# Gate and node scores computed in the attention stages, a decoder of four layers on one Trainium2 core

## The chip, the cores and the metric

The kernel runs on one core of one Trainium2 chip. A core has TensorE (PE, matrix products and transposes into PSUM), VectorE (DVE), ScalarE (ACT), GpSimd (POOL) and SyncE (SP), which here issues most transfers; each works through its own queue in order, and semaphores are the only ties between them. The metric is the device time of one execution in microseconds (us).

## The reference

2048 tokens of width 256 (8 sequences of 256, or 4 blocks of 512) go through four layers. Each layer adds to the tokens an attention of their normalised form, times a gate, then a feed-forward part, again times a gate:

```python
x = x + tanh(g_xattn[i]) * attention_i(layernorm(x), ctx, ...)
x = x + tanh(g_ffn[i])   * ffn_i(layernorm(x), ...)
```

- layer 0: causal attention of 16 heads; eight experts, each token to its two best by `logits = xf @ Wg`, and one shared expert for all;
- layer 1: attention of 16 heads; four experts, each token to its best by `x @ Wg + bg`;
- layer 2: an attention without softmax, so linear, with a layer norm behind it; three trees of depth 4 (queries, keys, values). A tree has 15 nodes, and `score = xf . node_w[cur] + node_b[cur]` sends a token left or right down to one of 16 leaves, each a small two-layer network; then a softmax attention over the three results;
- layer 3: an attention with padding and an expert for all tokens.

## The kernel before

Nine stages follow each other, with a barrier of all engines between them: set-up, heads of layer 0, experts 0, heads of layer 1, experts 1 (`phase_resident`), linear attention, trees, padded attention, last. The tokens stay in SBUF as `x_tok`. The last step of every attention is the layer norm and its transpose into `xnT` (features on partitions), which the next stage multiplies.

**Heads (`phase_heads`).** 8 batches of 256 tokens go through a pipeline written out in units, 8 to a batch. `AT` says at which unit of a batch a kind of work stands in every engine's queue: key and query projections (K, Q), transposed negated maxima (NMT, L781), values, sums (AV), transposes to tokens and back (TOK, BACK), output (WO) and the layer norm's transposes (LNT, L835 by way of the helper L310). Banks 4 to 7 of PSUM are given out in turn to all kinds but S, TOK and WO, so a product waits until ScalarE has emptied the bank four before (`a_ready`). GpSimd writes the normalised rows of a batch to `xs` (L563), TensorE transposes them, ScalarE copies them to `xnT` (L314).

**Experts (`phase_experts`, `phase_resident`).** They open with the gate scores: `xnT` as stationary matrix against 8 or 4 columns of `gatew` for 16 tiles of tokens (L1389, L1894); then TensorE turns `xnT` back into token rows (L1398, L1903), ScalarE copies these to `x_rows`, and SyncE stores them to the tensor `xg`. VectorE in a chain of small steps (each waits for the last by `link`) finds the expert of each token, TensorE counts (L1405, L1910), VectorE derives places and one-hot tables (to L1150, L1720), TensorE folds these into the table of rows per step (L1412, L1917). Beside this chain TensorE runs the shared expert (up L1420, down L1429), in the second case key and value products of the linear attention (L1927) and their head products (L1940). Then a ring of steps gathers 128 rows of `xg` each, applies an expert and scatters the result.

**Linear attention (`phase_linear`).** Four blocks of 512. TensorE per block: queries (L2126), context (L2133), output (L2141), then the transposes of the block before (`norm_T`, L310) into banks 7 and 6. VectorE per block: addition (L2102), a norm, the update of `x_tok`, a second norm, and its result into `xs4`. GpSimd adds rows ahead (L2036, L2039) and makes the power of each norm (L269).

**Trees (`phase_trees`).** They open with the node scores for 45 columns (L2637) into banks 4 and 5 and transposes back (L2650) into `x_row`; VectorE adds the bias (L2350) and walks the trees to the leaf, TensorE counts (L2655), VectorE computes the rows (to L2405), GpSimd scatters the token rows of each tree by 16 indirect transfers (L2527), SyncE loads them step by step (L2489). Ahead of that chain ScalarE and VectorE split the leaf biases into three bf16 parts (L2546 to L2550), SyncE places two of them (L2483). Beside it TensorE makes key and value projections for layer 3 (L2671, L2678).

## Time and profile before

| | us |
|---|---|
| median of three runs | 1660.34 (1660.16 to 1661.23) |
| the profiled execution | 1667.07 |
| its span, first to last instruction | 1665.3 |
| TensorE busy in the span | 1450.9 (87%) |
| VectorE, ScalarE, GpSimd busy | 682.7, 634.1, 485.5 |
| mean granted clock of TensorE | 0.915 |

The span is cut by the barriers, so a stage's time is set by the engine that ends it last, and stages add up. Heads of layer 0 run until 268, experts 0 until about 704, heads 1 until 910, experts 1 until 1149, the linear attention until 1225, the trees until 1466. In a timeline row the columns are start and length in us, engine, line, operation, output and inputs, shape of one and number of instructions; the brackets hold the idle time in front and what ended it. "issue" is idle time that no semaphore explains. PEclk 0.50 is 1.2 GHz, 1.00 is 2.4 GHz.

### The profile page before, as it was taken

Reading aid. Unit: us, or ns where it says so; the run is one execution under the profiler, and the core shown is the slowest. Engines: PE = TensorE matmul, PEld = TensorE weight load, DVE = VectorE, ACT = ScalarE, POOL = GpSimd, SP = SyncE. Lnnn points to the kernel's source line nnn. Section 1 sums busy time; section 2 is a strip of 40 time slices with the busy share of each in tenths; the row PEclk is TensorE's granted clock in tenths of the full one; section 3 lists DMA queues with packets and bytes.
Section 4 is the critical chain, followed back from the end, with each engine's and each line's share of the span. In section 5 each row is a group of like instructions: output and inputs, shape, how many; then the busy total and the mean of one; then the engine's idle time right before and its main releaser. Section 6 shows DMA issues by size and latency. Waiting matters only on the chain. (4 is left out here: it accounts for less than half of the span.)

```text
span 1665.3 us, 29521 instructions
## 1 busy us (share of the span) xinstructions
PE 1450.9 (87%) x9881; PEld 1171.4 (70%) x9882; DVE 682.7 (41%) x1865; ACT 634.1 (38%) x1415; POOL 485.5 (29%) x545
## 2 busy tenths in 40 slices
PE   4999997999999999799997989975668898877598
PEld 3466676689999996457775889963466787645487
DVE  3345542510000005356762410017863553649576
ACT  2244451234444442136563334431233444323352
POOL 2444551012222220132322012213406635121330
PEclk7899996999999999869998899996869999978799
DMA  5800003635656653000001836540033976010000
GB/s 169 253 2 2 2 2 110 198 114 205 199 192 206 203 177 117 0 1 2 2 2 34 261 102 200 192 138 17 1 126 123 289 227 190 15 51 1 1 25 25
DMA packets 111835, 173.73 MB, mean 104 GB/s; under 512 B 20315, under 2 KB 88557, under 8 KB 111225
## 3 DMA queue, kind: packets, MB, share of 16 engines
q1 hardware_dynamic: 101567, 144.26, 27.3%
q0 software_dynamic: 10176, 28.24, 4.7%
q8 instruction: 58, 0.95, 0.2%
q14 instruction: 34, 0.28, 0.1%
HBM read 133.06 MB, written 39.35 MB: 104 GB/s over the span
## 5 line engine op out<-in xcount | busy, mean ns | idle before, releaser
L682 DVE TENSOR_REDUCE nmax<-ps 128x2 f32<-128x512 f32 (+1 forms) x256 | 145.6, 617 | 129.7 <-PE ps L860 79.9
L1355 ACT ACTIVATE kT<-ps,b_sb 128x128 f32<-128x128 f32 x312 | 114.5, 367 | 155.9 <-PE ps L1472 134.7
L642 ACT ACTIVATE wbuf<-ps 128x512 f32<-128x512 f32 (+1 forms) x256 | 123.7, 542 | 95.0 <-PE ps L883 93.9
L1472 PEld LDWEIGHTS ps<-qT,wbuf 128*128 128x128 f32 x1248 | 145.4, 192 | 3.9 <-issue 1.9
L1472 PE MATMUL ps<-qT,wbuf 128*128 128x128 f32 x1248 | 145.7, 275 | 1.7 <-issue 1.7
L1482 PE MATMUL ps<-L0f_second,kT 128*128 x624 | 141.2, 380 | 0.0
L269 POOL TENSOR_TENSOR sm<-sm,mhalf 128x4 f32<-128x4 f32 (+1 forms) x40 | 43.8, 1094 | 317.2 <-DVE sm L264 317.2
L1482 PEld LDWEIGHTS ps<-L0f_second,kT 128*128 128x128 f32 x624 | 115.8, 191 | 13.8
L314 ACT ACTIVATE xnT<-ps 128x512 f32<-128x512 f32 (+1 forms) x64 | 37.1, 596 | 195.6 <-PE ps L310 93.4
L883 PE MATMUL ps<-nmT_r,sel_r 32*128 32x256 f32 (+1 forms) x512 | 109.4, 429 | 0.0
L1302 POOL DMA_INDIRECT qT<-expert_rows,rowt x39 | 38.0, 974 | 158.9 <-PE ps L1461 106.5
L1868 ACT ACTIVATE kT<-ps,b_sb 128x128 f32<-128x128 f32 x152 | 55.6, 367 | 73.4 <-PE ps L1959 63.4
L542 POOL TENSOR_SCALAR hbuf<-kT,sel 128x512 f32<-128x512 f32 x32 | 49.5, 1562 | 94.1 <-ACT kT L593 94.1
L850 PE MATMUL ps<-hbuf,qT 32*128 32x512 f32 (+1 forms) x256 | 70.9, 675 | 4.2 <-POOL hbuf L542 2.6
L1959 PEld LDWEIGHTS ps<-qT,wbuf 128*128 128x128 f32 x608 | 72.6, 196 | 2.4 <-ACT qT L1862 1.5
L1959 PE MATMUL ps<-qT,wbuf 128*128 128x128 f32 x608 | 72.9, 280 | 1.1 <-ACT qT L1862 1.1
L879 PE MATMUL ps<-qT,hbuf 32*128 32x256 f32 (+1 forms) x512 | 73.1, 385 | 0.0
L552 POOL TENSOR_SCALAR_AFFINE_SELECT wbuf<-wbuf 128x256 f32<-128x256 f32 x128 | 50.2, 411 | 75.9 <-ACT wbuf L642 73.5
L1969 PE MATMUL ps<-wbuf,kT 128*128 x304 | 68.8, 380 | 0.0
L879 PE MATMUL ps<-stage,hbuf 32*128 32x256 f32 (+1 forms) x512 | 67.6, 375 | 0.3 <-ACT xnT L314 0.3
L850 PE MATMUL ps<-hbuf,stage 32*128 32x512 f32 (+1 forms) x256 | 67.8, 573 | 0.0
L1195 DVE TENSOR_TENSOR oT<-ps,ts 128x256 f32<-128x256 f32 x20 | 8.5, 425 | 139.8 <-PE ps L1482 139.8
(445 smaller groups left out, 3137.2 us busy)
## 6 DMA issues: line engine op xcount, KB each, us to landing
wbuf<-in_L_w SPq DMA_DIRECT2D x66, 1024.0 KB, 5.4
tree_rows<-rt SPq DMA_DIRECT2D x3, 3151.0 KB, 26.8
prob<-tree_rows SPq DMA_DIRECT2D x69, 137.0 KB
tree_outputs<-probT SPq DMA_DIRECT2D x69, 128.0 KB
L0f_second<-in_L_w SPq DMA_DIRECT2D x8, 1024.0 KB, 10.4
ts<-in_L_b SPq DMA_DIRECT2D x58, 128.0 KB, 2.9
wbuf<-in_L_rec SPq DMA_DIRECT2D x3, 2048.0 KB, 10.4
expert_rows<-vbuf SPq DMA_DIRECT2D x2, 2048.0 KB, 7.5
```

The source lines that it names most:

```text
L552: pool.affine_select(out=diag, in_=diag, pattern=[[0, 2], [1, P]], compare_op=ALU.is_ge, fill=0.0, base=0, channel_multiplier=-1).then_inc ...
L642: act.activation(PT[:, k, :, q0:], ps[:, a_bank("ST", b, k), :].rearrange("p (h s) -> p h s", h=2)[:, :, q0:], ACT.Exp, scale=scale).then_ ...
L682: ins = dve.tensor_reduce(nmax[:, b % 2, qt, h:h + 2], bank[:, :, 0:keys(qt)], AXX, ALU.max, negate=True)
L850: ins = pe.matmul(bank[:, :, 0:kk], qTb[blk % 2][r, g, u * SEQ + qt * P:u * SEQ + (qt + 1) * P], kmb[blk % 2][r, :, g, u * SEQ:u * SEQ + k ...
L879: pe.matmul(out, kmb[blk % 2][r, e, g, u * SEQ + kt * P:u * SEQ + (kt + 1) * P], qTb[blk % 2][r, g, u * SEQ + q0:(u + 1) * SEQ], start=Tru ...
L883: ins = pe.matmul(out, sel_r[r, h:h + 1].broadcast_to([2 * HD, P]), nmT_r[b % 2][r, q0:], start=False, stop=True)
L1355: act.activation(hs[:, f, :], hidden(f), func, bias=b1_sb[:, v, f:f + 1]).then_inc(h_in, 1)
L1472: ins = pe.matmul(hidden(f), first[v][:, kk, f * P:(f + 1) * P], xgT[:, kk, :], start=(kk == 0), stop=(kk == KD - 1))
L1482: ins = pe.matmul(ps[:, 4 + v, 0:D], hs[:, f, :], second[:, ds(e, 1), f * D:(f + 1) * D][:, 0, :], start=(f == 0), stop=(f == NF - 1))
L1868: act.activation(hs[:, f, :], hidden(f), func, bias=b1_sb[:, v, f:f + 1]).then_inc(h_in, 1)
L1959: ins = pe.matmul(hidden(f), first[v][:, kk, f * P:(f + 1) * P], xgT[:, kk, :], start=(kk == 0), stop=(kk == KD - 1))
L1969: ins = pe.matmul(ps[:, 4 + v, 0:D], hs[:, f, :], second[:, ds(e, 1), f * D:(f + 1) * D][:, 0, :], start=(f == 0), stop=(f == NF - 1))
```

## The change

The scores and the token rows are made where `xnT` is made.

- Heads: two units behind LNT a new kind GATE multiplies the batch's two tiles of `xnT` with the gate columns of the coming experts; ScalarE copies the scores to `logit`. SyncE stores `xs` of each batch to `xg`; GpSimd waits for the store before it writes `xs` again. In layer 1 some kinds stand one unit later.
- Experts: scores, transposes back, copies and the row store go. The counts move behind the up pass of the shared block (`between`), in the second case behind the second key and value tile; there the table product moves behind the sixth tile and all head products behind the eighth.
- Linear attention: the loops over blocks are written out. The norm's result goes straight to `x_row`, the room in which the trees want the rows. TensorE multiplies a block's `xnT` with the node columns into bank 7 (`node_products`), VectorE adds the node bias (`node_scores`).
- Trees: scores, transposes back and their copies go. The second and third part of the bias split move: VectorE's subtractions behind its chain, ScalarE's copies among the key and value copies of blocks 2 and 3.

```diff
@@ phase_heads
+            if causal_l:
+                AT = {"K0": -6, "K1": -6, "Q0": -4, "Q1": -4, "NMT": 8, "V": 12, "AV0": 16, "AV1": 20,
+                      "TOK0": 22, "TOK1": 22, "BACK": 24, "WO": 26, "LNT": 32}
+            else:
+                AT = {"K0": -6, "K1": -5, "Q0": -4, "Q1": -3, "NMT": 9, "V": 12, "AV0": 16, "AV1": 20,
+                      "TOK0": 22, "TOK1": 23, "BACK": 25, "WO": 27, "LNT": 32}
+            AT["GATE"] = AT["LNT"] + 2
+                    for b in range(NBATCH):
+                        sp.wait_ge(xs_in, b + 1)
+                        sp.dma_start(a["xg"][b * SEQ:(b + 1) * SEQ].rearrange("(t p) d -> p t d", p=P), xs[:, :, :]).then_inc(kept, 16)
+                    sp.wait_ge(kept, NBATCH * 16)
+                            pool.wait_ge(kept, b * 16)
+                    def keep_gates(b):
+                        act.wait_ge(a_full, a_no["GATE", b] + 1)
+                        act.activation(logit[:, 2 * b:2 * b + 2, 0:n_exp], ps[:, a_bank("GATE", b), 0:2 * n_exp].rearrange("p (t e) -> p t e", t=2),
+                                       ACT.Identity).then_inc(a_free, 1)
+                    def gates_of(b):
+                        bank = a_ready("GATE", b)
+                        pe.wait_ge(a_free, a_no["LNT", b] + 1)
+                        for t in range(2):
+                            for k in range(KD):
+                                ins = pe.matmul(ps[:, bank, t * n_exp:(t + 1) * n_exp], xnT[:, k, (2 * b + t) * P:(2 * b + t + 1) * P],
+                                                gatew[:, k, first_gate:first_gate + n_exp], start=(k == 0), stop=(k == KD - 1))
+                        ins.then_inc(a_full, 1)
@@ phase_experts (the same cuts in phase_resident)
-                    sp.wait_ge(r_in, NT // 2)
-                    sp.dma_start(a["xg"][0:T].rearrange("(t p) d -> p t d", p=P), x_rows).then_inc(sent, 16)
-                    for j in range(NT // 2):
-                        act.wait_ge(r_full, j + 1)
-                        act.activation(x_rows[:, 2 * j:2 * j + 2, :], ps[:, j % 4, :].rearrange("p (t d) -> p t d", t=2),
-                                       ACT.Identity).then_inc(r_in, 1)
-                    for t in range(NT):
-                        for k in range(KD):
-                            ins = pe.matmul(ps[:, 7, t * n_exp:(t + 1) * n_exp], xnT[:, k, t * P:(t + 1) * P],
-                                            gatew[:, k, go:go + n_exp], start=(k == 0), stop=(k == KD - 1))
-                    ins.then_inc(routed, 1)
...
-                        shared_block(0, 0, early)
+                        shared_block(0, 0, early, count)
                         make_table()
                         shared_block(1, 1, early)
@@ phase_resident
                     for e in range(2 * NB):
                         key_value(e)
-                        if e == NB - 1:
+                        if e == 1:
+                            count()
+                        if e == 5:
                             make_table()
-                        if NB <= e < 2 * NB - 1:
-                            product(e - NB)
-                    product(NB - 1)
+                    for blk in range(NB):
+                        product(blk)
@@ phase_linear, VectorE
+                    def node_scores(blk):
+                        dve.wait_ge(nodes, blk + 1)
+                        dve.tensor_tensor(node_sums[:, blk * 4:blk * 4 + 4, :], ps[:, 7, 0:4 * TREES * NODES].rearrange("p (t j) -> p t j", t=4),
+                                          small[:, E1:].unsqueeze(1).broadcast_to([P, 4, TREES * NODES]), ALU.add).then_inc(nodes_in, 1)
...
                         nrm.statistics(dve, blk, 0, xp)
-                        wait(dve, xT_in, blk * 2)
-                        nrm.result(dve, blk, 0, lambda t: xs4[:, t, :], xp)
+                        if blk >= 2:
+                            node_scores(blk - 2)
+                        if blk + 1 < NB:
+                            dve.wait_ge(pre, blk * 2 + 4)
+                        nrm.result(dve, blk, 0, lambda t: x_row(blk * 4 + t)[:, 0:D], xp)
+                    node_scores(NB - 2)
+                    node_scores(NB - 1)
@@ phase_linear, TensorE
                     def norm_T(blk):
                         pe.wait_ge(nrm.link, nrm.done(blk, 0))
+                        wait(pe, nodes_in, blk)
...
+                    def node_products(blk):
+                        pe.wait_ge(xT_in, blk * 2 + 2)
+                        for t in range(4):
+                            q = slice(t * TREES * NODES, (t + 1) * TREES * NODES)
+                            for k in range(KD):
+                                ins = pe.matmul(ps[:, 7, q], xnT[:, k, (blk * 4 + t) * P:(blk * 4 + t + 1) * P],
+                                                gatew[:, k, E0 - 1 + E1:E0 - 1 + E1 + TREES * NODES], start=(k == 0), stop=(k == KD - 1))
+                        ins.then_inc(nodes, 1)
...
                         pe.wait_ge(kv_in, blk + 1)
+                        if blk >= 2:
+                            node_products(blk - 2)
...
+                    for blk in range(NB):
+                        body(blk, blk == 0)
+                    node_products(NB - 2)
+                    norm_T(NB - 1)
+                    node_products(NB - 1)
@@ phase_trees, ScalarE, in the loop of key and value copies
+                        if blk == 2:
+                            act.wait_ge(part, 2)
+                            act.activation(b2_mid, b2x, ACT.Identity).then_inc(part, 1)
+                        if blk == 3:
+                            act.wait_ge(part, 4)
+                            act.activation(b2_low, b2x, ACT.Identity).then_inc(part, 1)
```

## Rows read from the trace of the kernel before

**Rows 1.** Two stretches: length; busy us and instructions of PE, PEld, DVE, ACT, POOL; clock; DMA.
```profile
140.00:160.00 20.00, 19.12 (x235) 13.58 (x234) 11.69 (x31) 9.28 (x21) 8.60 (x17) 1.00 0.01 2
780.00:800.00 20.00, 19.60 (x242) 15.10 (x234) 15.52 (x37) 11.73 (x22) 4.35 (x6) 1.00 0.01 2
```

**Rows 2.** Line L781 in all: idle time before it, by releaser, and times.
```profile
  DVE nm_r L693: 9.9, 14
```

**Rows 3.** Timeline, end of the first attention, start of the first experts: start, length.
```profile
246.64 0.60 PE L310 MATMUL ps<-ident,xs 128*128 128x128 f32 x4
...
267.43 0.60 ACT L314 ACTIVATE xnT<-ps 128x512 f32<-128x512 f32 x1 [10.00 <-PE ps L310]
...
268.87 13.79 PE L1389 MATMUL ps<-gatew,xnT 128*128 128x8 f32 x64 [1.47 <-PEq L113]
...
289.80 0.39 PE L1406 MATMUL ps<-rsum,oT 128*128 128x128 f32 x2
...
290.03 13.90 PE L1420 MATMUL ps<-xnT,wbuf 128*128 128x512 f32 x32
...
307.43 1.45 DVE L1150 TENSOR_TENSOR hbuf<-hbuf,oT 128x1248 bf16<-128x1248 bf16 x1
...
317.57 1.86 PE L1412 MATMUL ps<-hbuf 128*128 128x117 bf16 x32
```

**Rows 4.** Timeline, start of the second experts.
```profile
910.24 13.79 PE L1894 MATMUL ps<-gatew,xnT 128*128 128x4 f32 x64 [1.46 <-PEq L113]
...
931.25 0.39 PE L1911 MATMUL ps<-rsum,oT 128*128 128x64 f32 x2
...
941.33 0.47 DVE L1720 TENSOR_TENSOR kT<-kT,oT 128x304 bf16<-128x304 bf16 x1
...
968.90 2.66 PE L1940 MATMUL ps<-probT,hbuf 128*128 128x128 f32 x16 [3.08 <-DVE probT L1735]
```

**Rows 5.** Timeline, start of the trees.
```profile
1225.85 13.86 PE L2637 MATMUL ps<-gatew,xnT 128*128 128x45 f32 x64 [1.47 <-PEq L113]
...
1237.59 1.91 ACT L2550 ACTIVATE prob<-probT 6x2048 bf16<-6x2048 f32 x1 [2.35 <-DVE probT L2344]
...
1247.26 0.56 DVE L2378 COPY hbuf<-ps 128x384 f32<-128x384 f32 x1
...
1249.23 3.69 PE L2671 MATMUL ps<-rowsF,ctxT 128*128 128x256 f32 x16 [0.78 <-ACT rowsF L2561]
...
1255.93 0.19 DVE L2405 CAST rowt<-hbuf 128x48 int32<-128x48 f32 x1
...
1273.62 0.60 ACT L2566 ACTIVATE wbuf<-ps 128x512 f32<-128x512 f32 x1 [1.13 <-PE ps L2671]
...
1278.41 4.72 SPq L2489 DMA_DIRECT2D prob<-tree_rows  x8
```

**Rows 6.** Busy time in two stretches; PEclk is the granted clock.
```profile
286.00:290.00 4.00, 3.12 (x21) 2.91 (x20) 1.05 (x5) 2.87 (x6) 0.00 (x0) 0.81 0.00 0
...
970.00:975.00 5.00, 3.87 (x20) 3.50 (x19) 0.00 (x0) 1.48 (x3) 0.94 (x1) 0.52 0.09 26
```

**Rows 7.** Timeline, third and fourth blocks of the linear attention.
```profile
1196.38 1.97 PE L310 MATMUL ps<-ident,hbuf 128*128 128x128 f32 x8 [4.94 <-DVE hbuf L275]
...
1206.29 1.01 POOL L269 TENSOR_TENSOR sm<-sm,mhalf 128x4 f32<-128x4 f32 x1 [4.66 <-DVE sm L264]
...
1210.60 0.87 DVE L2102 SCALAR_TENSOR_TENSOR hbuf<-ps,anym,wbuf 128x256 f32<-128x256 f32 x2 [0.84 <-PE ps L2141]
...
1219.86 1.01 POOL L269 TENSOR_TENSOR sm<-sm,mhalf 128x4 f32<-128x4 f32 x1 [4.67 <-DVE sm L264]
...
1224.41 0.60 ACT L314 ACTIVATE xnT<-ps 128x512 f32<-128x512 f32 x1 [0.26 <-PE ps L310]
```

**Rows 8.** DMA issues: KB each, median us to landing.
```profile
attw<-in_attw SPq DMA_DIRECT2D x1, 1024.0 KB, 8.4
...
b_sb<-in_L_b1r SPq DMA_DIRECT2D x58, 4.0 KB, 1.6
```

More of the change, by code:

```diff
@@ L673, in _ @@
                             keep_normal(b)
+                        b = due("GATE", unit)
+                        if b is not None:
+                            keep_gates(b)
                 @block.vector
@@ L931, in _ @@
                             normal_T(b)
+                        b = due("GATE", unit)
+                        if b is not None:
+                            gates_of(b)
         def phase_experts(l, func, gi, keep, prefetch):
@@ L1090, in _ @@
                         bg = small[:, 0:E1].unsqueeze(1).broadcast_to([P, NT, E1])
-                        step(dve.tensor_tensor(lg, raw, bg, ALU.add))
+                        step(dve.tensor_tensor(lg, lg, bg, ALU.add))
                         one_hot(lg, r1[:, 0, :], wide(0))
@@ L1422, in shared_block @@
                             ins.then_inc(h_full, 1)
+                        between()
                         for tp in range(2):
@@ L2024, in phase_linear @@
             post, nrm = Norm(n + "post", 1, 4), Norm(n + "norm", 1, 4)
-            ts4, xs4 = (hbuf[:, i * 1024:(i + 1) * 1024].rearrange("p (t d) -> p t d", t=4) for i in range(2))
+            ts4 = hbuf[:, 0:1024].rearrange("p (t d) -> p t d", t=4)
             xb = wbuf[:, 0].rearrange("p (t d) -> p t d", t=NT)
@@ L2058, in _ @@
                     add_rows(0)
-                    with pool.Fori(0, NB - 1) as blk:
-                        body(blk, False)
-                    body(NB - 1, True)
+                    for blk in range(NB):
+                        body(blk, blk == NB - 1)
                 @block.scalar
@@ L2079, in body @@
                             norm_T(blk - 1)
-                    blocks(act, body, norm_T)
+                    for blk in range(NB):
+                        body(blk, blk == 0)
+                    norm_T(NB - 1)
                 @block.vector
@@ L2095, in _ @@
                     dve.wait_ge(scaled, 1)
-                    with dve.Fori(0, NB) as blk:
+                    def node_scores(blk):
+                        dve.wait_ge(nodes, blk + 1)
+                        dve.tensor_tensor(node_sums[:, blk * 4:blk * 4 + 4, :], ps[:, 7, 0:4 * TREES * NODES].rearrange("p (t j) -> p t j", t=4),
+                                          small[:, E1:].unsqueeze(1).broadcast_to([P, 4, TREES * NODES]), ALU.add).then_inc(nodes_in, 1)
+                    for blk in range(NB):
                         dve.wait_ge(pre, blk * 2 + 2)
@@ L2193, in decoder_kernel, with x_row @@
-        vtok = rowsF[:, 4:8, :]
+                    for blk in range(NB):
+                        body(blk, blk == 0)
+                    node_products(NB - 2)
+                    norm_T(NB - 1)
+                    node_products(NB - 1)
+        def x_row(i):
+            if i < NT - 2:
+                return vbuf[:, i * ROW:(i + 1) * ROW]
+            return stage[:, :, :].rearrange("p k t -> p (k t)")[:, (i - NT + 2) * ROW:(i - NT + 3) * ROW]
+        node_sums = hbuf[:, 2304:2304 + NT * TREES * NODES].rearrange("p (t j) -> p t j", j=TREES * NODES)
@@ L2338, in step @@
                         dve.wait_ge(link, count[0])
[L2340 to L2353 removed]
+                    step(dve.tensor_scalar(decs[:, :, 0:NODES], node_sums.rearrange("p t (r j) -> p (t r) j", r=TREES), 0.0, None, ALU.is_ge))
                     step(dve.tensor_copy(chA[:, :, 1:2], decs[:, :, 0:1]))
```

186 lines of the change are left out of this document (35 added, 151 removed).

## The prediction

> **What bounds the kernel now.** I read the profile in this order. First the table of busy time in chosen stretches, to see whether TensorE (PE) sets the pace of the two attentions with heads. It does: in twenty us it is busy for 19.12 in the first and 19.60 in the second [rows 1]. What it waits for there is mainly the negated maxima, in front of the transposes of L781 [rows 2]. So products added inside these loops are paid for. Then the timeline across the three places where a feed-forward stage starts. Each begins with gate or node scores and transposes back to token rows, and TensorE does nothing else: 21.2 us in the first (268.87 to 290.03) [rows 3], 21.4 in the second (910.24 to 931.64) [rows 4], 23.4 in the trees (1225.85 to 1249.23, with the counts) [rows 5]. Reader: look at the pitch, 13.79 us for 64 passes, 0.215 us each, against 0.11 for the transposes at 246.64 (0.60 us for four, of which 0.27 is the last one's own run) [rows 3]. The scores run at the lower of the clock's two levels, 1.2 GHz; about 5 us after the transposes began it rose to 2.4 (a mean of 0.81 over 286 to 290) [rows 6]. Last the timeline of the linear attention, where VectorE's chain of each block is the path and TensorE waits for it [rows 7].
>
> I call X the first instruction of a stage. Edits are summed stage by stage against the profiled execution (span 1665.3, execution 1667.07 us); the median of the runs is 1660.34, 0.4% lower, and a sum of a few us needs no scaling.
>
> **First attention with heads.** Each of 8 batches gets 8 passes (two tiles, two halves, two passes per fp32 product), a ScalarE copy and a 256 KB store of token rows. At the full clock a pass costs 0.11 us, from the transposes at 246.64 [rows 3], plus some 0.1 to change over: 0.97. Batches 0 to 5 fall where TensorE sets the pace: 5.8. Batch 6 falls into its wait for the last update. Batch 7 comes after everything: the stage ended with ScalarE's copy at 268.03 [rows 3]; now follow 8 passes at 0.215 plus a fill (1.9), and the copy with its waits (0.5): 2.4. SyncE waits for stores there, but the last row tile is ready before the transposes of batch 7, and the store lands beside the 3.5 us of transposes, copies and gates. Were that cover gone, a late landing would add its excess. Bounds for a gate group: 0 (it fits a gap) and 1.7 (low clock). Sum **+8.2**, between +2.4 and +13.
>
> **First experts.** The opening goes: 21.2 us. The shared block's up pass starts at X. It took 13.9 us [rows 3]; TensorE comes from a wait, so by the rise seen in [rows 6] the first 5 us run at half speed: +2.5. ScalarE first waits for VectorE's 12 steps and the exponential (4 us), but the first of eight results takes TensorE 3.4 us at the low clock and four may run ahead, so this is covered. The counts now follow the up pass and end at X+16.9. From the counts (290.19) to the one-hot table (308.88) VectorE needs 18.7 us [rows 3]: X+35.5. The down pass, 13.6 us between the up pass and 317.57 [rows 3], is done at X+30.5, so TensorE waits 5.0 us in front of the table product. This is where a part of the gain goes. Its clock has then fallen again (at 970 to 975, behind a wait of 3 us, the mean was 0.52 [rows 4, 6]): +2.75. Table product done near X+40.0; before, it was 319.4, X+50.6. **−10.4**, between −13.4 (no fall) and −8. The row DMA is no longer issued here; gathers wait for the indices, after the table, as before.
>
> **Second attention with heads.** The same gates: +5.8 and +2.4. Here the order is spread too: maxima transposes, back transposes and output products one unit later. The wait for the maxima, 9.9 us over 14 of both stages [rows 2], about 0.4 per batch in this one, goes, and some bank waits with it: −3, an estimate (0 to −5). At the end the transposes of batch 6 now stand in front of the last context transposes: +1.3. **+6.5**, between +2 and +11.
>
> **Second experts.** The key and value products start when their weights land. Issued at 910.6, these take 8.4 us [rows 8]: X+8.8, and the low clock costs 2.6. Everything from the end of the counts (931.64) to the end of the last head product (971.56) is 39.9 us, of which TensorE waited 3.1 for VectorE in front of the last [rows 4] and 0.3 elsewhere; with the counts (0.5) inside, the new end is X+8.8+2.6+0.5+36.5 = X+48.4, against X+61.3: −12.9. Does a wait take its place? The counts, behind two of eight key and value tiles (about 3.6 us each by this stretch), end at X+19.1; VectorE's chain to the one-hots takes 10.2 us (931.64 to 941.80) [rows 4], to X+29.3, and four more tiles take TensorE to X+33.6: no. The bias additions come behind the table, but now all eight tiles stand before the head products, so they keep just ahead. The clock no longer falls in front of the ring [rows 6]: −0.7. **−13.6**, between −16 and −10.
>
> **Linear attention.** This is the step I looked at longest. The node products write bank 7, which the transposes of the next block need. The transposes of block b now wait until VectorE has taken the node scores of block b−1; and VectorE takes those of block b−1 in its turn b+1, behind both norms of that turn. Block 1: the transposes ran at 1196.38 and the next block's queries followed at once [rows 7]. Now they wait for the end of VectorE's turn 2, just before the power at 1206.29 [rows 7], plus 0.45 for the node scores: +10.4. Queued behind them on TensorE are queries, context and output of block 3, for which VectorE waits (its addition at 1210.60 [rows 7]). In front of that context stand 16 more passes: +1.8. So the power of block 3, 1219.86 [rows 7], moves by 12.2 to 1232.1. Then comes a chain that was not there. Before, from this power to the end of the last copy (1225.01) it was 5.2 us. Now: node scores of 1 (0.35), transposes of 2 (2.0), copy (0.65), 16 products (3.65 at 0.215), scores (0.55), transposes of 3 (2.0), copy (0.65), products (3.65), scores (0.55): 14.2, to 1246.2. **+21.2**, between +17 (products at the full clock) and +24. Nothing hides it: TensorE has no other work at that place.
>
> **Trees.** VectorE starts at X. The counts wait for ScalarE's value weights, which wait for the first split of the biases (3.2 us until its bias has landed, then 1.91 us as for the split at 1237.59 [rows 5]): X+5.8, and four passes at the low clock end at X+8.5, when VectorE is done with what precedes them (7.5 us from the products' end at 1239.71 to 1247.26 [rows 5]). From there to the row numbers at 1256.12 it is 8.9 us [rows 5]: they stand at X+17.5 against X+30.3, −12.8. The 16 scatters behind them take 22.3 to the first row load at 1278.41 [rows 5]: X+39.8. But two of three splits now stand in ScalarE's queue among the key and value copies. Those start at X+12.7; ScalarE's second copy of block 3 came at 1274.22, 25.0 after their start at 1249.23 [rows 5]: X+37.7. Then 1.9 for the split, two SyncE issues 1.6, a landing, and only then the first row load. The landing isn't in the trace; the nearest row is the 4 KB bias load, 1.6 us; bounds 0 and 8.4, the 1 MB load [rows 8]. I take 1.9, as 24 KB go out of 6 partitions. First row load X+43.1, against X+52.6: **−9.5**, between −12.8 and −3.
>
> The Trainium skill, DMA: Bandwidth & Descriptors, section Anatomy of one DMA, gives a transfer (issued there by GpSimd, here by SyncE) about 2.0 us whatever its size, most of it the receipt of the write. The 1.6 us of the bias load is below that; with 2.0 the stage would gain 9.4 in place of 9.5, and the sum would be 0.1 higher.
>
> **Sum.** 8.2 − 10.4 + 6.5 − 13.6 + 21.2 − 9.5 = +2.4. The predicted time is **1662.7** us.
>
> **Rivals.** *Gates ride in gaps, faster.* TensorE's ends are modelled, and if the two loops have slack that the rows don't show, the twelve gate groups cost nothing: −11.6, 1651. For it: about 0.4 to 0.9 us per twenty idle. Against: that idle time lies in front of L781, a place of its own. Chance 0.15.
> *The linear attention's hold is shorter, faster.* If TensorE gets past the wait of the transposes one block earlier, the 10.4 don't appear: 1652. It speaks against it that in-order queues leave no other order. 0.05.
> *The openings give more, faster.* No clock fall in the first experts (−3), the bias splits not late (−3.3): 1656. 0.12.
> *Banks, slower.* The gate products take one more of the four rotating banks, so the next transposed scores need a bank that ScalarE hasn't emptied. Place: the unit behind each gate group; price one exponential, 0.6 us, in 12 groups, 7.2: 1670. It decides, that is reaches +3.3, from 0.08 us a group. Against: WO or key products stand between. 0.15.
> *The linear tail or the splits longer, slower.* Upper bounds of both, +2.8 and +6.5; half of it gives 1667. 0.18.
> *The change does nothing*: the removed openings are idle cover for something else, such as the second linear weights of the experts or their loads; then only additions stay, +36: 1696. Against: each opening has TensorE busy with nothing else, and loads are asked for before it; 0.01.
> The sum as it stands, within 3 us: 0.34.
>
> **How the numbers follow.** A measurement of this kernel can tell 0.2%, 3.3 us, from no change: 1657.0 to 1663.7. The forecast's own case lies mostly in it, with its upper part beyond. Faster: 0.15 + 0.05 + 0.10 = 0.30; same: 0.24 of the forecast, 0.02 of the openings and 0.07 of the slower cases, 0.33; slower: 0.10 of the forecast, 0.26 of the slower cases and 0.01, 0.37. The range takes in most of both sides: 1652.5 to 1670.5.
>
> **What would show it.** In the changed profile: TensorE idle for 4 to 6 us before L1412's table product; its key products starting 8 to 9 us after the second experts' start; transposes of block 1 in the linear attention beginning only at VectorE's third turn, 10 us late, and that stage 97 us long instead of 76; the transposes of its last two blocks some 7 us apart with thin products between; the trees' row loads 43 us after X, just behind the copy of the biases, not behind the scatters. Wrong if the linear stage grows by less than 15 us, if a heads stage grows by less than 3 or more than 13, or if the weights land earlier than 8 us.

## The result: 0.8% slower, where no change was forecast

The changed kernel takes 1676.0 us (median of 10 runs, 1667.8 to 1682.7), the kernel before in the same series 1660.9 (10 runs, 1658.2 to 1664.7); the ratio is 1.0083, interval 1.0063 to 1.0103. The forecast was 1662.7, with a range up to 1670.5. The profiled execution of the changed kernel took 1674.7 us (span 1672.9), 0.1% below its median; that of before, 1667.07, lay 0.4% above its own. So the stages of the two traces add up to 7.6 us of difference, the medians to 15.1.

| stage (from TensorE's first instruction) | before, us | after, us | difference | forecast |
|---|---|---|---|---|
| to the end of the first attention with heads | 268.9 | 269.3 | +0.4 | +8.2 |
| first experts | 436.1 | 424.8 | −11.3 | −10.4 |
| second attention with heads | 205.2 | 232.1 | **+26.8** | +6.5 |
| second experts | 239.4 | 224.5 | −14.9 | −13.6 |
| linear attention | 76.2 | 94.3 | +18.1 | +21.2 |
| trees | 241.0 | 229.9 | −11.1 | −9.5 |
| rest | 198.4 | 198.1 | −0.3 | 0 |

(The second experts begin at 926.1 in the changed kernel; their first product comes 8.4 us later, with its weights.) Four of the six terms hold within 3.1 us. The first attention misses by 7.8 in this pair of traces, the second by 20.

### The profile page after: what moved, and what is told of

Its sections match the earlier page's. It is cut to its first block and busy times, and to the rows that moved or that the text cites. A ratio compares the mean times of both kernels' runs of the same rounds, so it can differ in the third digit from the quotient of the medians.

```text
span 1672.9 us, 29189 instructions
## 1 busy us (share of the span) xinstructions
PE 1433.9 (86%) x9785; PEld 1145.0 (68%) x9786; DVE 683.9 (41%) x1866; ACT 622.9 (37%) x1399; POOL 490.5 (29%) x545
## 5 line engine op out<-in xcount | busy, mean ns | idle before, releaser
L269 POOL TENSOR_TENSOR sm<-sm,mhalf 128x4 f32<-128x4 f32 (+1 forms) x40 | 43.8, 1094 | 325.0 <-DVE sm L264 325.0
L1485 PEld LDWEIGHTS ps<-L0f_second,kT 128*128 128x128 f32 x624 | 115.8, 191 | 13.8
L879 PE MATMUL ps<-hbuf,qT 32*128 32x512 f32 (+1 forms) x256 | 70.6, 662 | 5.7 <-POOL hbuf L553 4.9
L908 PE MATMUL ps<-qT,hbuf 32*128 32x256 f32 (+1 forms) x512 | 73.8, 384 | 0.0
L563 POOL TENSOR_SCALAR_AFFINE_SELECT wbuf<-wbuf 128x256 f32<-128x256 f32 x128 | 50.2, 411 | 79.8 <-ACT wbuf L659 77.5
L908 PE MATMUL ps<-stage,hbuf 32*128 32x256 f32 (+1 forms) x512 | 72.4, 383 | 0.9 <-ACT nmT_r L615 0.6
L879 PE MATMUL ps<-hbuf,stage 32*128 32x512 f32 (+1 forms) x256 | 68.0, 582 | 0.0
## 6 DMA issues: line engine op xcount, KB each, us to landing
wbuf<-in_L_rec SPq DMA_DIRECT2D x3, 2048.0 KB, 10.8
```

What stands on the lines that cost most here:

```text
L563: pool.affine_select(out=diag, in_=diag, pattern=[[0, 2], [1, P]], compare_op=ALU.is_ge, fill=0.0, base=0, channel_multiplier=-1).then_inc ...
L879: ins = pe.matmul(bank[:, :, 0:kk], qTb[blk % 2][r, g, u * SEQ + qt * P:u * SEQ + (qt + 1) * P], kmb[blk % 2][r, :, g, u * SEQ:u * SEQ + k ...
L908: pe.matmul(out, kmb[blk % 2][r, e, g, u * SEQ + kt * P:u * SEQ + (kt + 1) * P], qTb[blk % 2][r, g, u * SEQ + q0:(u + 1) * SEQ], start=Tru ...
L1485: ins = pe.matmul(ps[:, 4 + v, 0:D], hs[:, f, :], second[:, ds(e, 1), f * D:(f + 1) * D][:, 0, :], start=(f == 0), stop=(f == NF - 1))
```

## The profile after

Busy time in stretches of the changed kernel. The columns are the stretch, its length, busy us and instructions of PE, PEld, DVE, ACT and POOL, the granted clock, and the DMA share and rate. The first two answer to [rows 1], the next two to [rows 6].

```profile
140.00:160.00 20.00, 19.12 (x206) 12.85 (x205) 9.66 (x24) 9.42 (x21) 8.58 (x16) 1.00 0.04 14
780.00:800.00 20.00, 20.00 (x217) 14.99 (x219) 13.48 (x33) 11.17 (x23) 3.14 (x3) 1.00 0.05 15
...
269.00:274.00 5.00, 4.75 (x6) 2.19 (x7) 3.66 (x13) 0.79 (x2) 1.31 (x8) 0.50 0.70 209
274.00:279.00 5.00, 5.00 (x12) 2.11 (x11) 0.00 (x0) 1.37 (x2) 0.00 (x0) 0.94 1.08 351
...
874.88:888.50 13.62, 13.62 (x73) 8.85 (x72) 2.50 (x11) 3.05 (x7) 3.15 (x3) 0.52 0.06 21
```

In the second attention TensorE no longer waits at all between 780 and 800: the wait for the maxima of [rows 2] is gone from this attention, as the change's new order makes it (in both attentions together 9.9 us over 14 times before, now 7.5 over 8, all of them in the first). The stage is longer nevertheless. The last line is new: for 13.6 us, late in the second attention, TensorE was busy all the time at 1.2 GHz.

The start of the first experts, answering to [rows 3] (start, length, engine, line; X is again the first instruction of a stage). The gates of batch 7 stand at the end of the attention; the up pass starts at X, and TensorE waits 4.93 us in front of the table product. The forecast said 5.0.

```profile
266.08 1.84 PE L864 MATMUL ps<-gatew,xnT 128*128 128x8 f32 x8 [0.78 <-ACT xnT L314]
...
285.71 0.39 PE L1407 MATMUL ps<-rsum,oT 128*128 128x128 f32 x2
...
305.06 3.15 PE L1414 MATMUL ps<-hbuf 128*128 128x117 bf16 x32 [4.93 <-DVE hbuf L1174]
```

The start of the second experts, answering to [rows 4]: the key products wait for the weights, and the counts stand behind two tiles and begin at X+18.2 (forecast: done at X+19.1). The wait of 3.08 us in front of the last head product is gone; that product ends at 973.3, X+47.2 (forecast X+48.4).

```profile
934.48 9.98 PE L1899 MATMUL ps<-attw,ctxT 128*128 128x256 f32 x32 [9.38 <-DMA attw<-in_attw]
944.30 0.33 PE L1882 MATMUL ps<-rsum,oT 128*128 128x64 f32 x2
...
969.57 3.74 PE L1912 MATMUL ps<-probT,hbuf 128*128 128x128 f32 x32
```

The linear attention, answering to [rows 7]. Line L2109 holds the transposes, L2117 the node products, L2073 VectorE's node scores.

```profile
1206.49 0.34 DVE L2073 TENSOR_TENSOR hbuf<-ps,small 128x180 f32<-128x180 f32 x1
...
1206.97 1.94 PE L2109 MATMUL ps<-ident,vbuf 128*128 128x128 f32 x8 [13.29 <-DVE hbuf L2073]
...
1230.57 1.94 PE L2109 MATMUL ps<-ident,vbuf 128*128 128x128 f32 x8 [9.53 <-DVE hbuf L2073]
1233.20 3.64 PE L2117 MATMUL ps<-gatew,xnT 128*128 128x45 f32 x16 [0.69 <-ACT xnT L314]
1237.37 1.09 PE L2109 MATMUL ps<-ident,vbuf 128*128 128x128 f32 x4 [0.53 <-DVE hbuf L2073]
...
1239.99 3.64 PE L2117 MATMUL ps<-gatew,xnT 128*128 128x45 f32 x16 [0.69 <-ACT xnT L314]
```

Both things foretold are there: the transposes of block 1 stand idle for 13.3 us until VectorE has taken the scores of block 0 at the end of its third turn, and behind the last turn comes a chain of two transposes and two groups of thin products, 6.8 us apart.

The start of the trees, answering to [rows 5]: second and third split of the biases on ScalarE, their two stores on SyncE's queue (SPq), the sixteenth indirect scatter on GpSimd, the first row load.

```profile
1274.21 1.89 ACT L2511 ACTIVATE prob<-probT 6x2048 bf16<-6x2048 f32 x1
...
1281.10 1.89 ACT L2514 ACTIVATE prob<-probT 6x2048 bf16<-6x2048 f32 x1
```

```profile
1283.08 1.56 SPq L2434 DMA_DIRECT2D attw<-prob  x2
1288.63 4.67 SPq L2440 DMA_DIRECT2D prob<-tree_rows  x8
```

```profile
1286.09 0.96 POOL L2478 DMA_INDIRECT tree_rows<-stage,rowt  x1 [0.30 <-issue]
```

The row load is at X+43.8 (forecast X+43.1). Which of the two, splits or scatters, holds it can't be read here: both end shortly before.

Last the second attention itself. In the kernel before, a unit's score product (L850) and transposed score product (L879), which use different rows of the array, start together:

```profile
773.55 0.70 PE L850 MATMUL ps<-hbuf,stage 32*128 32x512 f32 x2
773.57 0.70 PE L879 MATMUL ps<-stage,hbuf 32*128 32x256 f32 x4
```

In the changed kernel, behind the maxima transposes (L801) and the back transposes, four passes of the score product (now L879) run alone, and the transposed one (L908) starts 0.7 us behind them, just after ScalarE's copy of the maxima (L615) has ended at 758.57. Further down come the stretch at the low clock and the tail:

```profile
757.11 0.44 PE L801 MATMUL ps<-ident,nm_r 128*128 128x128 f32 x2
757.39 0.60 PE L310 MATMUL ps<-ident,probT 128*128 128x128 f32 x4
757.92 1.13 PE L879 MATMUL ps<-hbuf,stage 32*128 32x512 f32 x4
758.18 0.39 ACT L615 ACTIVATE nmT_r<-ps 128x256 fp32r<-128x256 f32 x1
758.63 0.70 PE L908 MATMUL ps<-stage,hbuf 32*128 32x256 f32 x4
...
873.90 1.05 PE L864 MATMUL ps<-gatew,xnT 128*128 128x4 f32 x8
...
876.91 3.78 PE L850 MATMUL ps<-attw,oT 128*128 128x256 f32 x8
...
909.74 1.84 PE L864 MATMUL ps<-gatew,xnT 128*128 128x4 f32 x8 [0.34 <-ACT xnT L314]
911.44 3.76 PE L850 MATMUL ps<-attw,oT 128*128 128x256 f32 x8
```

The unit at 757.92 takes 2.0 us; the same unit in a form that overlaps takes 1.3 (at 760.98 in this trace). At 876.91 the output product of batch 5 takes 3.78 us in place of 1.89 to 2.00, behind a lone gate group. At 909.74 the gates of batch 6 stand in front of the output product of batch 7, which everything else waits for.

The Trainium skill, TensorEngine Tiling (Array Packing), section Tiling Modes, says that different tiles of the array run in parallel and that changing the mode of tiling drains it. The trace agrees with the first (0.70 us beside each other, 1.13 and then more one after the other). What a change of mode costs by itself no run here isolates.

## Experiments

All times are ratios to the kernel before on the same chip. For the second attention two more numbers are taken from each trace: the time between the maxima transposes of batch 2 and those of batch 6 (four batches of the steady part; three gate groups lie in it), and the length of the stage, from its first key product to the first instruction of the next stage. Kernels with the same second attention show how far one trace can be trusted: the first number is 92.5 in after, e3 and e4 and 86.3 in e1, e5 and e6, each time within 0.02 us; the stage took 232.1, 232.0 and 228.9, and 209.3, 211.5 and 209.3.

| kernel | ratio (interval) | batch 2 to 6 | stage |
|---|---|---|---|
| before | 1 | 84.7 | 205.2 |
| after | 1.0083 (1.0063 to 1.0103) | 92.5 | 232.1 |
| e1: after, old order | 0.9951 (0.9932 to 0.9969) | 86.3 | 209.3 |
| e2: before, new order | 1.0064 (1.0039 to 1.0089) | 88.9 | 216.0 |
| e7: after, gates a unit later | 1.0039 (1.0021 to 1.0057) | 91.3 | 222.6 |
| e5: e1 and e4 | 0.9868 (0.9838 to 0.9898) | 86.3 | 211.5 |
| e8: e5, key and query spread | 0.9890 (0.9864 to 0.9916) | 87.9 | 212.9 |
| e11: e5, maxima later | 0.9924 (0.9899 to 0.9949) | 91.2 | 218.1 |
| e12: e5, back and output later | 0.9940 (0.9918 to 0.9962) | 90.1 | 219.5 |
| e9: e5, gates twice | 0.9957 (0.9934 to 0.9979) | 89.0 | 217.4 |

### e1 and e2: the order alone, the gates alone

e1 gives the second attention of the changed kernel its old order back; the gates stay.

```
-                AT = {"K0": -6, "K1": -5, "Q0": -4, "Q1": -3, "NMT": 9, ...
-                      "TOK0": 22, "TOK1": 23, "BACK": 25, "WO": 27, "LNT": 32}
+                AT = {"K0": -6, "K1": -6, "Q0": -4, "Q1": -4, "NMT": 8, ...
+                      "TOK0": 22, "TOK1": 22, "BACK": 24, "WO": 26, "LNT": 32}
```

> The changed kernel, with the old order of steps in the second attention with heads (key and query products in pairs, maxima transposes, back transposes and output products one unit earlier); the gates stay. Theory 1, the spread order costs: in the changed trace the maxima transposes of the second attention come 46.3 us apart for two batches against 42.3 before, and two gate groups explain 2.1 of these 4; the rest, 0.9 a batch, belongs to the order. Then this kernel is 6 to 9 us below the changed one (about 1.004 of the kernel before) and the distance of two batches is 44.4. Theory 2, the gates cost all of it (products, and the bank that they take from the transposed scores): the distance stays 46 and the time that of the changed kernel, 1.008 to 1.009.

Measured 1654.8 us, 0.9951: faster than the kernel before, and 1.3% (22 us) below the changed one. Theory 1 holds in kind, and the size is more than twice what it said (6 to 9 us). The distance of two batches is 43.2 us where it said 44.4, so more of the loss than it thought belongs to the order.

e2 does the reverse in the kernel before:

```
+            if not causal_l:
+                AT.update({"K1": -5, "Q1": -3, "NMT": 9, "TOK1": 23, "BACK": 25, "WO": 27})
```

> The kernel before, with nothing but the new order of steps in its second attention with heads; no gates there. Theory 1 (the order costs): 1.003 to 1.005 of the kernel before, distance of two batches of maxima transposes 43.5 to 44.4 us instead of 42.3. Theory 2 (the gates cost): 1.000 and 42.3. My recorded forecast had the order at a gain of 3 us: 0.998.

Measured 1672.2 us, 1.0064, above the 1.005 that theory 1 allowed; theory 2 and the gain of my forecast are refuted. The maxima transposes of batches 2 and 6, in the kernels before, e1, e2 and after; the bracket is the idle time in front:

```profile
764.93 0.41 PE L781 MATMUL ps<-ident,nm_r 128*128 128x128 f32 x2 [0.40 <-DVE nm_r L693]
...
849.61 0.41 PE L781 MATMUL ps<-ident,nm_r 128*128 128x128 f32 x2 [0.40 <-DVE nm_r L693]
```

```profile
756.84 0.41 PE L801 MATMUL ps<-ident,nm_r 128*128 128x128 f32 x2 [0.40 <-DVE nm_r L713]
...
843.15 0.41 PE L801 MATMUL ps<-ident,nm_r 128*128 128x128 f32 x2 [0.40 <-DVE nm_r L713]
```

```profile
767.45 0.44 PE L783 MATMUL ps<-ident,nm_r 128*128 128x128 f32 x2
...
856.37 0.44 PE L783 MATMUL ps<-ident,nm_r 128*128 128x128 f32 x2
```

```profile
757.11 0.44 PE L801 MATMUL ps<-ident,nm_r 128*128 128x128 f32 x2
...
849.65 0.44 PE L801 MATMUL ps<-ident,nm_r 128*128 128x128 f32 x2
```

So the new order removes the wait of 0.4 us and yet costs 1.06 us a batch (88.9 against 84.7). The gates alone cost 1.6 us for three groups of 0.95 us each, 0.54 a group. In the stage: order +10.8, gates +4.0, both +26.8. That leaves 12.0 us that neither has alone: 2.0 of it in these four batches, 8.2 behind the maxima of batch 6. With the spread of the stage's length it is 7 to 12.

### e7: where the gates stand

```
-            AT["GATE"] = AT["LNT"] + 2
+            AT["GATE"] = AT["LNT"] + (2 if causal_l else 3)
```

> The changed kernel, with nothing altered but each gate group of the second attention one unit later, so that it stands behind the output product of the next batch (gates of 6 behind the output product of 7, not in front of it). The order alone cost 10.6 us without gates, order and gates together cost 21.6 us more than gates in the old order. Theory 1, the place of the gates makes the surplus of 11 (output products of batches 5 and 7 ran at half clock behind a lone gate group): 6 to 11 us below the changed kernel, 1.002 to 1.005 of the kernel before. Theory 2, the surplus is in banks and switching inside the loop: 1.007 or more.

Measured 1668.2 us, 1.0039: 7 us below the changed kernel, and the stage 9.5 us shorter (6.3 shorter than e4, which has the changed kernel's second attention too); 8.2 of the 9.5 lie behind the maxima of batch 6, where the surplus was. Of its 12.0 us, 2.5 are left. The output product of batch 5 stands ahead of its neighbour's gates and runs at the full clock:

```profile
874.09 1.99 PE L850 MATMUL ps<-attw,oT 128*128 128x256 f32 x8
875.92 0.95 PE L864 MATMUL ps<-gatew,xnT 128*128 128x4 f32 x8
```

The slow stretch, which the changed kernel has at 875 and which e3 and e4 (same second attention) show at the same step, is gone here, and in e1 and e2; its length is 13.6 us in the changed kernel but about 7 in e4. e7 moves every gate group of the stage, so it shows that the place of the gates decides over this stretch. It does not show that a gate group is what lowers the clock: in e11 (below) the clock falls at the same step for some 3 us, behind a wait of 1.08 us and with no gate group in front of the output product (3.24 us at 874.29). What the chip looks at when it lowers the clock stays open.

### e8, e11 and e12: which part of the order costs

All three stand on e5 (below); each moves one part of the new order.

```
e8:   "K1": -5, "Q1": -3
e11:  "NMT": 9
e12:  "TOK1": 23, "BACK": 25, "WO": 27, and gates at LNT + 3
```

> e5_both, with only the second key and the second query product one unit later, maxima, back and output products in their old places. In the changed trace eleven pairs of score tiles ran one after the other in place of beside each other, at 0.7 us each, against seven before. Theory 1, the shift of maxima, back and output products costs, the key and query products nothing: within 0.1% of e5_both. Theory 2, the four lone projection groups a pair of batches cost (each broken into two runs, 0.14 us more for a run): 2 to 4 us above e5_both.

> e5_both, with only the maxima transposes of the second attention one unit later. So far the second attention is, from its first key product to the next stage (the key products of the experts less 8.4 us), 205.2 us before, 209.4 with gates alone, 216.0 with the new order alone, 212.8 with gates and the later second key and query products alone. Theory 1, the maxima: the transposed scores that need them now stand directly behind them and wait for ScalarE's copy, and they run one after the other; this is most of the order's 10.8: the stage takes 216 to 220, distance of two batches 44.5 or more. Theory 2, the wait of 0.4 us in front of them goes and nothing comes in its place, as my recorded forecast had it: distance 42.7 or less, stage 208 to 210.

> e5_both, with only the second token transposes, the back transposes and the output products of the second attention one unit later, and the gates one unit later too, so that they stay behind the output product. Theory 1 (the maxima make the order's loss): the stage stays within 3 us of 211.5, time within 0.2% of e5_both. Theory 2, the order's loss lies here, in the last batches, which end one unit later, and in the serial score tiles: 216 us or more, and the serial pairs of score tiles (7 in e5_both, 11 or 12 with the whole new order) rise above 9.

The key and query spread costs 1.3 us in the stage (0.4 a batch in the steady part), the later maxima 6.6, the later back transposes and output products 8.0. Alone they sum to 15.9, together (e7 less e5) they are 11.0, so they overlap. In time e8 is 0.2% above e5, within both intervals, so that its 1.6 us in the steady part, which fit theory 2 better, stand on the traces alone; e11 and e12 are 0.6% and 0.7% above e5. For the maxima theory 1 holds, and the trace of e11 shows how:

```profile
759.60 0.44 PE L801 MATMUL ps<-ident,nm_r 128*128 128x128 f32 x2
759.97 1.13 PE L879 MATMUL ps<-hbuf,stage 32*128 32x512 f32 x4
760.66 0.39 ACT L615 ACTIVATE nmT_r<-ps 128x256 fp32r<-128x256 f32 x1
761.11 0.70 PE L908 MATMUL ps<-stage,hbuf 32*128 32x256 f32 x4
```

The transposed scores of a batch begin in unit 10 and need ScalarE's copy of the maxima. With the maxima in unit 8, the sums (AV) and back transposes stand between (in e1 from 757.18 to 759.63, then both score products start together). In unit 9 of e11 nothing stands between: TensorE has only the score product to run, the copy ends at 761.05, the transposed scores start at 761.11, and the pair goes one after the other. No idle time appears, which is why the table of waits doesn't show it.

Units in which all four score passes ran before the first transposed one, between 735 and 880: 7 in each of after, e2, e3, e4, e7 and e11, the kernels with later maxima, and none in before, e1, e5, e8, e9 and e12. (The 7, 11 and 12 in two of the expectations count rows of score passes that last over 1.0 us, which also catches pairs that overlap in part.) The size fits too. In e5 the two score units behind a batch's maxima stand together and take 2.2 us. In e11 the first stands alone, 1.31 us, and the second takes 2.44: 1.55 more, less the wait of 0.4 that went, is 1.2 us a batch, and 91.2 less 86.3 over four batches is 1.2.

e12 has none of these units and loses 0.9 us a batch in the steady part. Its trace shows score units pulled apart: two in a row take 2.2 us in e5, two that stand alone between other kinds 1.31 each in e12. Over the batch behind the maxima of batch 2 the score units sum to 11.0 us against 10.4, and the transposes to tokens, key and output products, which now stand in smaller or other groups, take another 0.35 more. So the spread costs by breaking groups up as well as by the copy, and theory 2 of e12 had the place and the size right (216 us or more) and the serial pairs wrong (8 by its count).

### e9: what a gate group costs

Every gate group is issued twice in both attentions; the second writes the same numbers.

> e5_both, with every gate group of both attentions with heads issued twice (the second writes the same numbers again). Theory 1, a gap filled: in the second attention a group of 0.95 us moved the distance of two batches by 0.8 only (43.15 against 42.34), since TensorE no longer waits 0.4 us for the maxima; that gap is used up, so the second group costs its full 0.95, and the distance becomes 45.1; sixteen groups, 12 to 16 us above e5_both (0.995). Theory 2, TensorE has more slack than the rows show: under 0.6 us a group, less than 10 us (under 0.993).

Measured 1654.8 us, 0.9957: 0.9% or 15 us above e5 for sixteen groups, 0.9 each, as theory 1 said. In the steady part three extra groups take 2.7 us (89.0 less 86.3), 0.89 each, against 0.54 for the first ones: the first fill a gap, the second don't. The distance of 45.1 for two batches that was expected is too high (44.5), since it counts four groups where three lie.

### e3 and e4: the hold of bank 7

```
                         dve.wait_ge(pre, blk * 2 + 2)
+                        if blk >= 2:
+                            node_scores(blk - 2)
...
-                        if blk >= 2:
-                            node_scores(blk - 2)
```

> The changed kernel, with VectorE taking the node scores of block b-2 at the beginning of its turn b in the linear attention instead of behind both norms of that turn. Theory 1, the hold of bank 7: the transposes of block 1 no longer wait for the end of VectorE's third turn (13.3 us idle in front of them in the changed trace), but start about 10 us earlier, and the kernel is 9 to 11 us below the changed one (1.002 of the kernel before). Theory 2, the stage grew by the products and the tail alone: less than 3 us.

> The same as the run before, and in the last turn VectorE takes the scores of block 2 ahead of the last normalised rows, so that only one group of transposes, one of products and one of scores follows the last norm. Theory 1: 15 to 18 us below the changed kernel (0.998 to 1.000 of the kernel before), the linear stage about 79 us long against 94.3. Theory 2 (TensorE's products at the low clock fill the tail whatever the order): not more than 3 us below the run before.

e3: 1662.9 us, 1.0019 (0.9997 to 1.0041); e4: 1659.8, 0.9992 (0.9970 to 1.0014). The stage is 81.8 us long in e3 and 81.6 in e4, against 94.3. In e3 the transposes of block 1 wait 3.5 us in place of 13.3:

```profile
1200.41 1.94 PE L2109 MATMUL ps<-ident,vbuf 128*128 128x128 f32 x8 [3.46 <-DVE hbuf L2073]
```

The first move thus frees 12.5 us of the stage, and 10.6 of the time, as theory 1 said (9 to 11). The transposes and products of block 2 also slip ahead of VectorE's last norm: from the last power to the last scores it takes 9.5 us in place of 13.8. With that the second move has little left (9.2 us in e4): e4 is expected lower by 5 us and isn't, in its trace, and the intervals of the two times overlap.

### e5: both repairs

> The changed kernel with the old order in the second attention with heads and with VectorE taking the node scores early (both repairs together). If the two losses are apart from one another, their sizes add: 0.9951 and a further 0.0091 below it, about 0.986 of the kernel before, 1638 us. If they overlap (a cover that one removed was needed by the other), it stays above 0.990.

Measured 1637.2 us, 0.9868 (0.9838 to 0.9898), where 0.986 was expected: the losses add. It is the version to keep, 1.3% faster than the kernel before; e6 and e10 can't be told from it by their times. Its stages: first experts 424.9, second attention 211.5, second experts 223.2, linear 78.5, trees 226.5.

### e6: the splits of the biases

In the trees, ScalarE's second and third split each one block earlier, on e5.

> e5_both, with ScalarE's second and third split of the biases in the trees each one block of key and value copies earlier (7 us). Theory 1, my recorded step: the row loads wait for the last split, so they start 3 to 6 us earlier and the kernel is 3 us below e5_both (0.002). Theory 2, the indirect scatters end just as late (in the changed trace the sixteenth at X+42.2, the first row load at X+43.8): the row loads stay where they are within 1.5 us, and the time of e5_both within 0.1%.

Measured 1639.9 us, 0.9880 (0.9854 to 0.9905), no gain. SyncE's queue and the sixteenth scatter in e6, whose stage begins at 1210.50:

```profile
1241.43 1.55 SPq L2435 DMA_DIRECT2D attw<-prob  x2
...
1250.79 0.96 POOL L2479 DMA_INDIRECT tree_rows<-stage,rowt  x1 [0.30 <-issue]
...
1253.48 4.57 SPq L2441 DMA_DIRECT2D prob<-tree_rows  x8
```

The stores of the splits are issued at X+30.9 (in e5 at X+38.8), the row loads at X+43.0 (in e5 X+43.3). Theory 2 holds: the splits were never late. That the scatters hold the loads fits all four traces read for it: the first row load is issued 1.6 to 1.8 us behind the end of the sixteenth scatter in before, after, e5 and e6.

### e10: late gates into the wait for weights

On e5, the gates of batches 4 to 7 of the second attention move into the second experts, ahead of the wait for the weights.

> e5_both, with the gates of the last four batches of the second attention taken out of it and put at the start of the second experts, where TensorE waits 9.4 us for the weights (32 passes at 0.215 us, 6.9 us). Theory 1, that wait covers them: the attention ends 3 to 5 us earlier, the key and value products start 8 to 9 us after the stage as before, and the kernel is 3 to 5 us below e5_both (0.984). Theory 2: the counts behind the second key tile then come later or the weights land no later than the gates end, and nothing is gained: within 0.1%.

```profile
899.84 6.96 PE L1962 MATMUL ps<-gatew,xnT 128*128 128x4 f32 x32 [1.90 <-PEq L113]
908.51 8.85 PE L1902 MATMUL ps<-attw,ctxT 128*128 128x256 f32 x32 [1.71 <-DMA attw<-in_attw]
```

The wait in front of the key products falls from 9.4 to 1.7 us, and from the last maxima transposes to the first key product it takes 50.2 us, 54.1 in e5 and 52.8 in e6: 3.9 or 2.6 us less. The time, 1639.9 us and 0.9870 (0.9838 to 0.9902), doesn't show it; the interval is wider than that. The gain is shown in the traces and open in the time.

## Why the forecast was wrong, point by point

**The step that failed** is in the second attention: the spread order, put at "−3, an estimate (0 to −5)" because the wait for the maxima would go. The wait did go, 0.4 us a batch. In its place came +10.8 (e2) in the stage, outside the bounds: score products that no longer run beside each other, since ScalarE's copy of the maxima has lost its cover (6.6 us alone, e11), and score units pulled apart by the later back transposes and output products (8.0 alone, e12). I had read only idle time. The cover was in the trace of before, in pairs of lines that start together, and those I didn't read. No rival of mine named it. *Banks, slower* sat at the right place (transposed scores that start late, TensorE's time lost unseen), but blamed the gates' bank; e1, which keeps the gates in the rotation, shows no serial unit, as before. Two signs of being wrong that the forecast named came true: one heads stage grew by less than 3 us, the other by more than 13.

**The end of that stage.** I had +1.3 for back transposes behind others. Not seen: with output products one unit later and gates at LNT+2, the gates of batch 6 stand in front of the output product of batch 7, and the clock falls once behind the gates of batch 4, which stand alone. Order and gates together cost 7 to 12 us more than the two apart; 6 to 9.5 of it goes with the place of the gates (e7).

**The gates** were put at 5.8 + 2.4 in each attention. The lengths of the stages blur their price, since the clock in the first two batches, ahead of any gate group, differs from trace to trace: in the first attention the maxima transposes of these two batches lie 24.5 us apart in the traces of before and e2, 21.3 in that of the changed kernel, and 21.3 to 24.4 in the eleven kernels with gates once. From the second of them to the next stage it is 182.9 and 183.0 us without gates, 188.0 in the changed kernel and 187.8 to 190.5 in the eleven, 189.1 in their middle. In the second attention the same stretch is 162.4 in before, 167.9 in e1 and e6 and 169.1 in e5. So the gates cost about 6 us in each attention, not 8.2; the table's +0.4 is so small because the second maxima stood 4.7 us earlier, ahead of any gate group, and the term came out far from its forecast by that. The reason fits: a group fills part of the 0.4 us in front of the maxima and costs 0.54, its full price is 0.9 (e9), as worked out (0.97), and six groups with the 2.4 at the end make 5.6. The *gates ride in gaps* rival was right for a quarter of the sum.

**First experts** (−10.4; −11.3): the wait of 5.0 us in front of the table product measured 4.93. **Second experts** (−13.6; −14.9): weights at X+8.4, no wait in front of the last head product. Both terms hold.

**Linear attention** (+21.2; +18.1): the hold and the tail came as described. The tail, from the last power to the last scores, is 13.8 us (forecast 14.2; its nine items sum to 14.05). e3 confirms the cause by taking it away: 12.5 us for one moved call, 4.3 of them in the tail. The rival that the hold would be shorter is refuted.

**Trees** (−9.5; −11.1): the number came near by luck and its cause did not hold. The stage is too unsteady for more: it took 238.0 us in e2, whose trees are those of before (241.0), and 223.8 to 233.3 in the kernels with the changed trees. I let the splits come last (X+39.6, then stores and a landing). They were done at X+38.1, and e6 shows that scatters set the row load. From the row numbers to the first load they took 22.3 us in the trace of before and 26.4 (from 1262.2) in the changed one. The scatters took 4.1 us longer than assumed, and by that met the time at which the forecast let the splits end.

**The sum.** The stages came to +7.6 in the traces against +2.4 forecast, the medians to +15.1. The rest, 7.5 us, is the difference of how each profiled execution lies to its median. A forecast that adds a sum of some us to a median carries that error. The trace of before was 6 us slow; 3.0 of this is in the trees (241.0 against 238.0 in e2, the same program there), and the rest stays open. The slow start is hardly the reason: e2's trace has it too and lies only 1.3 us above its median.

The Trainium skill, TensorE: Matmul & The Clock Gate, Part 1, says that how many products run at the low clock varies from run to run of one kernel. The traces agree: e1 and e7 have the same first attention, and its first two groups of maxima transposes lie 24.4 us apart in e1 and 21.3 in e7, with a granted clock of 0.89 and 1.00 between 60 and 90 us.

## What to carry to other kernels

A wait that can be seen (0.4 us a batch) is not the price of the order around it: before moving a step, look at which instructions now start together, which groups stand unbroken, and what covers the copy between a product and its reader, since a lost overlap shows as busy time. When a change has several parts, time each alone: without the new order this one is 8 us faster than the kernel before, with it 15 us slower. And when a shared bank is taken over, read at the beginning of the reader's turn, not at its end.

## What the runs showed of the hardware

Two products that use different rows of the array (32 rows a pass) took 1.3 us for a unit when they started together, and 2.0 (changed kernel) or 2.4 (e11) when one waited, with no idle time recorded in any of them. Two such units in a row took 2.2 us in e5, two that stood alone between other products 1.3 each in e12.

In the changed kernel the clock stayed low for 13.6 us although TensorE was busy throughout (granted clock 0.52, busy 13.62 of 13.62 us), behind a lone group of eight thin passes (four columns). The fall recurred at the same step in three traces (876.9, 880.3 and 885.5, output product 3.78 us each time), and was absent in the kernels with another order there, except for part of a product in e11, behind a wait and without such a group. A wait of 0.64 us stood at 872.6, ahead of the gates; e7 has the same wait at 872.2, then output products and gates in the other order, and no fall.

32 thin passes at the low clock took 6.96 us in the wait for weights, 0.22 each, as before in [rows 4].
